# Experts add their rows to the residual rows in memory; targets' scores stored as contiguous rows

## The edit

The expert results are no longer stored apart: each scatter adds its rows to the residual rows in memory, and waits until the scatter before it has landed. Empty slots add to 512 spare rows. The stage behind only loads those sums, norms them and stores the norm. The array of separate results and that of the residual rows before the experts are gone. The target scores of rows1 and walk1 are stored by head as contiguous rows: rows1 collects them, turns them once at its end and stores one block per head; walk1 computes each tile's row by two more small products.

```diff
@@ Plan.clear
+            act.dma_start(dram["x2"][NODE_ROWS:NODE_ROWS + TRASH, :].rearrange("(p r) w -> p (r w)", p=128),
+                          nil[:, 0:TRASH // 128 * D]).then_inc(agg_clear, 16)
@@ SecondRows
+        self.er_row = [ph.sb(f"n_er{k}", [1, TILE]) for k in range(2)]
...
-        sp.dma_start(self.erd[bass.ds(row, TILE), :], self.z[k][:, D + 2:D + 3]).then_inc(self.landed[k], 16)
+        sp.dma_start(self.erd[:, bass.ds(row, TILE)], self.er_row[k][:, :]).then_inc(self.landed[k], 16)
...
+        act.activation(self.er_row[k][:, :], self.psZ[0:1, 512 - TILE:512], ACT.Copy)
...
-            last = pe.matmul(self.psZ[:, 0:D + 2], self.hT[:, hf, :], self.Waug[:, hf, :], start=hf == 0, stop=hf == HALVES - 1)
+            pe.matmul(self.psZ[:, 0:D + 2], self.hT[:, hf, :], self.Waug[:, hf, :], start=hf == 0, stop=hf == HALVES - 1)
+        for hf in range(HALVES):
+            last = pe.matmul(self.psZ[0:1, 512 - TILE:512], self.Waug[:, hf, D + 1:D + 2], self.hT[:, hf, :],
+                             start=hf == 0, stop=hf == HALVES - 1)
@@ PostRows
-        self.x1d, self.hd, self.mask, self.tile = dram["x1"], dram["h"], keep["mask"], keep["seqtile"]
+        self.x1d, self.hd, self.mask, self.tile = dram["x2"], dram["h"], keep["mask"], keep["seqtile"]
@@ edge_walk
-    er_line = dram["er2" if H == 2 else "er1"].rearrange("(o n) h -> o (n h)", o=1)
+    er_line = dram["er2" if H == 2 else "er1"].rearrange("(o h) n -> o (h n)", o=1)
...
-                    dve.tensor_copy(er[:, :, PT], erA[:, bass.ds(n0 * H, H)])
-                window = erA[:, bass.ds(n0 * H, WIN * H)].rearrange("p (n h) -> p n h", h=H)
+                    for h in range(H):
+                        dve.tensor_copy(er[:, h, PT:PT + 1], erA[:, bass.ds(n0 + h * NA, 1)])
                 for h in range(H):
-                    dve.tensor_tensor(picked[:, :, :], S0[k % HOTS][:, :, :], window[:, :, h].unsqueeze(1).to_broadcast(wide), ALU.mult)
+                    window = erA[:, bass.ds(n0 + h * NA, WIN)]
+                    dve.tensor_tensor(picked[:, :, :], S0[k % HOTS][:, :, :], window.unsqueeze(1).to_broadcast(wide), ALU.mult)
@@ attention_rows
-        parts = [ph.sb(f"parts{k}", [NT, CT, H]) for k in range(2)]
-        zero = ph.sb("zero", [WIN, H])
+        parts = ph.sb("parts", [NT, H, CHUNKS * CT])
+        er_rows = ph.sb("er_rows", [H * CHUNKS * CT, NT])
...
-                    sp.dma_start(chunk_rows(erd, c), parts[k][:, :, :]).then_inc(store[k], 16)
-                    sp.wait_ge(store[k], i * 32 + 32)
+                    sp.wait_ge(store[k], i * 16 + 16)
                     sp.sem_inc(stored2, 1)
+            sp.wait_ge(er_copied, 1)
+            for hd in range(H):
+                sp.dma_start(erd[hd:hd + 1, 0:NP].rearrange("o (c n) -> (o c) n", n=NT),
+                             er_rows[hd * CHUNKS * CT:(hd + 1) * CHUNKS * CT, :]).then_inc(er_landed, 16)
+            sp.wait_ge(er_landed, 16 * H)
...
+            act.wait_ge(er_turned, 1)
+            act.activation(er_rows[:, :], psE[:, 0:NT], ACT.Copy).then_inc(er_copied, 1)
...
+            pe.wait_ge(er_done, CHUNKS)
+            pe.transpose(psE[:, 0:NT], parts[:, :, :].rearrange("p h c -> p (h c)"), ident[0:NT, 0:NT]).then_inc(er_turned, 1)
...
-                er = z[k][:, :, :].rearrange("p t (h w) -> p t h w", w=HS)[:, :, :, HS - 1]
-                dve.tensor_copy(parts[k][:, :, :], er)
+                er = z[k][:, :, :].rearrange("p t (h w) -> p h t w", w=HS)[:, :, :, HS - 1]
+                dve.tensor_copy(parts[:, :, bass.ds(c * CT, CT)], er)
@@ dispatch
-            pool.iota(trashi[:, :], pattern=[[128, SLOT_COLS + 4]], base=2 * NP + 1, channel_multiplier=1)
+            pool.iota(trashi[:, :], pattern=[[0, (SLOT_COLS + 4) * 128 // TRASH], [128, TRASH // 128]], base=NODE_ROWS + 1,
+                      channel_multiplier=1)
...
-            dve.tensor_tensor(pad[:, :], pad[:, :], who[:, :], ALU.add)
             dve.tensor_tensor(second[:, :], who[:, :], second[:, :], ALU.subtract)
+            dve.drain()
+            dve.tensor_tensor(pad[:, :], pad[:, :], second[:, :], ALU.add)
@@ experts
-            def scatter(b, k):
+            def scatter(b, k, others):
                 pool.wait_ge(y_ready, b + 1)
+                pool.wait_ge(store[1 - k], others * (16 * BT) + 16 * BT)
                 pool.sem_inc(pair, 1)
                 for t in range(BT):
                     pool.indirect_dma_start(
-                        out=dram["ys"], out_offset=bass.IndirectOffsetOnAxis(ap=home[k][:, t:t + 1], axis=0),
-                        in_=y[k][:, t, :], in_offset=None).then_inc(store[k], 16)
+                        out=dram["x2"], out_offset=bass.IndirectOffsetOnAxis(ap=home[k][:, t:t + 1], axis=0),
+                        in_=y[k][:, t, :], in_offset=None, compute_op=ALU.add).then_inc(store[k], 16)
...
-                    scatter(i * 2 + k, k)
+                    scatter(i * 2 + k, k, i + k)
             for k in range(2):
-                scatter(m * 2 + k, k)
+                scatter(m * 2 + k, k, m + k)
@@ combine, replaced by second_norm
-def combine(nc, io, keep, dram):
...
+def second_norm(nc, io, keep, dram):
+    DEEP = 4
+    with Phase(nc, "norm2") as ph:
+        x2 = [ph.sb(f"x2{k}", [NT, CT, D]) for k in range(DEEP)]
+        h2 = [ph.sb(f"h2{k}", [NT, CT, D + 1]) for k in range(DEEP)]
         stats, rstd = ph.sb("stats", [NT, CT, 6]), ph.sb("rstd", [NT, CT])
         mv = [ph.sb(f"mv{k}", [NT, CT, 2]) for k in range(2)]
+        x2_in = [ph.sem(f"x2_in{k}") for k in range(DEEP)]
+        h2_landed = [ph.sem(f"h2_landed{k}") for k in range(DEEP)]
+        x2_used, var_ready, std_ready, h2_ready, tick = (ph.sem(n) for n in ("x2_used", "var_ready", "std_ready", "h2_ready", "tick"))
         block = ph.block()
         @block.sync
         def _(sp):
+            for c in range(CHUNKS):
                 sp.wait_ge(h2_ready, c + 1)
                 sp.sem_inc(tick, 1)
+                sp.dma_start(chunk_rows(dram["h2"], c), h2[c % DEEP][:, :, :]).then_inc(h2_landed[c % DEEP], 16)
+            for k in range(DEEP):
+                sp.wait_ge(h2_landed[k], 16 * len(range(k, CHUNKS, DEEP)))
         @block.gpsimd
         def _(pool):
+            for c in range(CHUNKS):
+                if c >= DEEP:
+                    pool.wait_ge(x2_used, c - DEEP + 1)
+                pool.dma_start(x2[c % DEEP][:, :, :], chunk_rows(dram["x2"], c)).then_inc(x2_in[c % DEEP], 16)
         @block.scalar
         def _(act):
+            for c in range(CHUNKS):
                 act.wait_ge(var_ready, c + 1)
+                act.activation(mv[c % 2][:, :, 1:2], mv[c % 2][:, :, 1:2], ACT.Sqrt).then_inc(std_ready, 1)
         @block.vector
         def _(dve):
+            for k in range(DEEP):
                 dve.memset(h2[k][:, :, D:D + 1], 1.0)
+            def measure(c):
+                dve.wait_ge(x2_in[c % DEEP], c // DEEP * 16 + 16)
+                layer_norm_stats(dve, x2[c % DEEP], stats, mv[c % 2])
                 dve.drain().then_inc(var_ready, 1)
+            def scale(c):
                 dve.wait_ge(std_ready, c + 1)
+                if c >= DEEP:
+                    dve.wait_ge(h2_landed[c % DEEP], c // DEEP * 16)
+                normalise(dve, h2[c % DEEP][:, :, 0:D], x2[c % DEEP], mv[c % 2], rstd)
                 dve.drain().then_inc(h2_ready, 1)
+                dve.sem_inc(x2_used, 1)
+            measure(0)
+            for c in range(CHUNKS):
+                if c + 1 < CHUNKS:
+                    measure(c + 1)
+                scale(c)
@@ program
-        "z2": scratch("z_two_heads", [NP, AGG_W + 4]), "er2": scratch("er_two_heads", [NA, 2]),
-        "z1": scratch("z_one_head", [NODE_ROWS, D + 3]), "er1": scratch("er_one_head", [NODE_ROWS, 1]),
+        "z2": scratch("z_two_heads", [NP, AGG_W + 4]), "er2": scratch("er_two_heads", [2, NA]),
-        "x1": scratch("x1", [NODE_ROWS, D]), "x2": scratch("x2", [NODE_ROWS, D]), "h2": scratch("h2", [NODE_ROWS, D + 1]),
-        "h": scratch("h", [NODE_ROWS, D]), "ys": scratch("y_tokens", [2 * NP + SLOTS + 512, D]),
+        "x2": scratch("x2", [NODE_ROWS + TRASH, D]), "h2": scratch("h2", [NODE_ROWS, D + 1]),
+        "h": scratch("h", [NODE_ROWS, D]),
```

More of the change, by code:

```diff
@@ L60 @@
 SLOT_COLS = SLOTS // 128
+TRASH = 2 * BLOCK
+assert (SLOT_COLS + 4) % (TRASH // 128) == 0
 CAPACITY = float(-(-N * 5 // (4 * EXPERTS)))
@@ L179, in __init__ @@
         pieces = [(r, min(r + 1280, NODE_ROWS)) for r in range(0, NODE_ROWS, 1280)]
-        CLEARS = len(pieces) + 2
+        CLEARS = len(pieces) + 3
         def clear(act):
@@ L1219, in attention_rows @@
         z = [ph.sb(f"z{k}", [NT, CT, RW]) for k in range(2)]
-        parts = [ph.sb(f"parts{k}", [NT, CT, H]) for k in range(2)]
-        zero = ph.sb("zero", [WIN, H])
+        parts = ph.sb("parts", [NT, H, CHUNKS * CT])
+        er_rows = ph.sb("er_rows", [H * CHUNKS * CT, NT])
+        zero = ph.sb("zero", [H, WIN])
```

(41 more changed lines are left out.)

## The program it belongs to

```python
x = x + gat2(relu(gat1(layernorm(x))))       # two heads, then one; softmax over each target's edges
x = x + experts(layernorm(x))                # top 2 of 8 experts: gelu(h @ W1 + b1) @ W2 + b2, summed
x = x + mean_layer(layernorm(x))             # weighted mean over edges, two products, layer norm
x = x + two_experts(layernorm(x))            # one pair of experts for all rows, layer norm
# in gat: e = leaky_relu(el[src] + er[dst]); er is the target's score, one per node and head
```

## Where the time went without the edit

| | before |
|---|---|
| median of 3 runs | 4407.91 us |
| the profiled execution's own time | 4420.1 us |
| its span | 4418.4 us |
| PE busy | 2875.3 us (65%) |
| POOL busy | 2626.3 us (59%) |
| DVE busy | 2070.5 us (47%) |
| ACT busy | 1638.6 us (37%) |
| bytes moved | 598.77 MB, mean 136 GB/s |

### Profiler output for the unedited kernel

How to read it: one execution, slowest core, us unless ns; L and a number is a source line. 1 busy time by engine, 2 the same in 40 slices (tenths; PEclk the granted TensorE clock), 3 DMA queues, 4 the chain that set the end, 5 groups by cost and what they waited for, 6 DMA issues and landing times. The chain is left out here.

```text
span 4418.4 us, 61829 instructions
## 1 busy us (share of the span) xinstructions
PE 2875.3 (65%) x11722; PEld 1810.7 (41%) x11722; DVE 2070.5 (47%) x6161; ACT 1638.6 (37%) x4965; POOL 2626.3 (59%) x2692
## 2 busy tenths in 40 slices
PE   5256566666625666666664999706676667673999
PEld 3133333333313333333333888603444444442666
DVE  5467777777715555655556122172323232323222
ACT  2133333333323444444440333204554555552223
POOL 1377777777627777777750445417777777770121
PEclk9577777778867777777776999957887878786999
DMA  6667777776634555555541666595555555552111
GB/s 176 173 122 121 124 126 124 121 128 123 106 88 133 138 139 137 140 137 136 142 107 51 202 218 223 181 275 141 149 143 150 143 149 142 149 136 68 43 57 56
DMA packets 365077, 598.77 MB, mean 136 GB/s; under 512 B 85628, under 2 KB 257706, under 8 KB 363658
## 3 DMA queue, kind: packets, MB, share of 16 engines
q0 software_dynamic: 132640, 374.21, 37.4%
q1 hardware_dynamic: 196106, 184.44, 13.7%
q10 hardware_dynamic: 36160, 38.56, 2.9%
HBM read 487.65 MB, written 109.30 MB: 135 GB/s over the span
## 5 line engine op out<-in xcount | busy, mean ns | idle before, releaser
L816 POOL DMA_INDIRECT walk_rows<-z_one_head,walk_idx x784 | 763.6, 974 | 328.5 <-issue 227.6
L816 POOL DMA_INDIRECT walk_rows<-z_two_heads,walk_idx x784 | 786.6, 1003 | 286.1 <-issue 227.7
L1952 POOL DMA_INDIRECT walk_rows<-h,walk_idx x784 | 745.1, 950 | 263.8 <-issue 236.8
L2097 PE MATMUL walk_ps_part<-walk_rows,walk_whot 128*80 128x257 f32 x1568 | 516.2, 468 | 311.6 <-DMA walk_rows<-h,walk_idx 249.6
L956 PE MATMUL walk_ps_part<-walk_rows,walk_whot 128*80 128x257 f32 x1568 | 549.4, 486 | 0.0
L919 PE MATMUL walk_ps_row_scores<-keep_ident,walk_rows 128*32 128x128 f32 (+1 forms) x98 | 35.4, 361 | 786.4 <-DMA walk_rows<-z_two_heads,walk_idx 443.0
L956 PE MATMUL walk_ps_part<-walk_rows,walk_hot 128*80 128x258 f32 x1568 | 502.6, 451 | 0.0
L2097 PEld LDWEIGHTS walk_ps_part<-walk_rows,walk_whot 128*80 128x80 f32 x1568 | 265.6, 184 | 490.5 <-issue 454.7
L919 PEld LDWEIGHTS walk_ps_row_scores<-keep_ident,walk_rows 128*32 128x32 f32 (+1 forms) x98 | 9.8, 100 | 827.4 <-issue 827.4
L956 PEld LDWEIGHTS walk_ps_part<-walk_rows,walk_whot 128*80 128x80 f32 x1568 | 264.7, 188 | 136.5 <-issue 98.0
L956 PEld LDWEIGHTS walk_ps_part<-walk_rows,walk_hot 128*80 128x80 f32 x1568 | 249.6, 174 | 108.4 <-issue 55.1
(11 more groups left out here) (377 smaller groups left out, 5123.0 us busy)
## 6 DMA issues: line engine op xcount, KB each, us to landing
exp_w<-in_ffn_W SPq DMA_DIRECT2D x108, 512.0 KB
agg<-walk_window ACTq DMA_DIRECT2D x198, 80.3 KB
walk_n_agg<-agg SPq DMA_DIRECT2D x104, 128.5 KB, 2.7
x<-walk_n_x SPq DMA_DIRECT2D x104, 128.0 KB, 3.0
h<-walk_n_h SPq DMA_DIRECT2D x104, 128.0 KB, 2.7
walk_rows<-z_two_heads,walk_idx POOLq DMA_INDIRECT x784, 4.8
walk_rows<-z_one_head,walk_idx POOLq DMA_INDIRECT x784, 3.0
comb_ya<-y_tokens POOLq DMA_DIRECT2D x28, 448.0 KB, 8.2
```

Source lines behind the costliest of these rows:

```text
L816: pool.indirect_dma_start(out=Z[k // 2][:, k % 2 * GROUP_TILES + t, :], out_offset=None, in_=table, in_offset=bass.IndirectOffsetOnAxis(ap ...
L1952: pool.indirect_dma_start(out=Z[k // 2][:, k % 2 * GROUP_TILES + t, :], out_offset=None, in_=table, in_offset=bass.IndirectOffsetOnAxis(ap ...
L2097: last = pe.matmul(P[k % 2][0:WIN, 0:HW], S[k % HOTS][:, t, :], Z[k // 2][:, k % 2 * GROUP_TILES + t, :], start=t == 0, stop=t == GROUP_TI ...
```

## Timing with the edit

The kernel now needs 1.6% less time.

The changed kernel takes 4338.53 us (median of 4 runs, 4329.91 to 4352.85) against 4410.84 us (4400.53 to 4421.76) measured beside it: ratio 0.9836, 95% interval 0.9818 to 0.9854. That is 72 us less where 40 were forecast, and just under the lower end of the range, 4345 us.

What follows compares the result with a forecast made beforehand. The prediction took VectorE to bound the stage replacing combine, TensorE to pace the experts and GpSimd's gather issue the walks. Sum: 4408 - 52 (combine) + 10 (experts) + 2 (scores), about 4368 us, range 4345 to 4425 us.

Steps and rivals of the forecast that it cites:

- Combine: Stage behind the experts: reading one array and writing one hands the limit to VectorE, about 67 us instead of 119, 52 saved.
- Experts: Expert stage: each adding scatter waits for the one before and lands 1 to 2 us later, perhaps 10 us lost.
- Scores: First stage and first walk: scores as rows remove small pieces, but GpSimd's gather issue paces the walks; 0 to 4 us lost.
- serial tail: End of the first stage: transpose, copy and store of the scores in series, within the 0 to 4 us lost.
- The other side: Expert stage: an adding scatter landing in 9 us costs 135 us, kernel near 4490 us; chance of slower 0.17.
- strided windows: First walk, follow-up rival: VectorE's strided windows held GpSimd's issue back; restoring them gives about 4377 us; no chance given.
- TensorE's granted clock: First walk, follow-up rival: the clock held GpSimd's issue back; column restored, kernel stays about 4338 us; no chance given.

## Looking back

### Why the prediction was wrong: scores stored in pieces of 4 and 8 bytes held up other transfers

**The main cause of the size of the gain** is the part that was taken for worthless. Storing the targets' scores as contiguous rows, put alone into the kernel before, made it 39 us faster (4374.67 against 4413.89 us, interval of the ratio 0.9893 to 0.9932). Undoing one line of it, the first walk's store of 128 scores as a column of 4-byte pieces, took the changed kernel from 4338.53 to 4382.87 us and its first walk from 1075.6 to 1123.2 us. Spread 64 bytes apart, as many such pieces cost that walk 9 us. The rest of the 72 us, 33 by medians, comes from experts that add in memory and a norm that reads one array: in the traces about 50 us won in combine less 13 lost in the expert stage.

**Combine: right.** It was to save 52 us, since it moved 31.4 MB at about 305 GB/s, and the stage in its place moves 12.5 MB and is paced by VectorE at some 4 us a chunk. (The traces have 32.2 and 12.9 MB, which changes little.) It went from 118.7 to 68.5 us, at 4.2 us a chunk: 50 us.

**Experts: right in size, by luck.** 10 us were to be lost because an adding scatter lands 1 to 2 us later, for which no row stood. The stage lost 12.7 us. The landing, counted from the issue's start, hardly changed, 4.9 to 5.2 us, but the adding scatter's issue on GpSimd grew from 997 to 1602 ns, and its bytes went out in more packets: 13,568 of 1 KB in the stretch below, one for each row, where the plain scatter's carried four rows each. Transfers from 2400 to 2820 us after the change (busy tenths, the queue of gathers and scatters, the scatter):

```profile
DMA  8878978978978978978877977977877878888942
...
q0 software_dynamic: 20064, 27.01, 34.0%
...
x<-exp_y,exp_home POOLq DMA_INDIRECT x106, 5.2
```

Over the like stretch before (2450 to 2860 us) that queue moved the same 27.01 MB with 18.5% of the engines' time; now it takes 34.0%. GpSimd did wait 37.8 us for landings, but what TensorE lost is a wait for loads: idle time ahead of its first product that a bias load, issued with the weights, ended went from 5.0 to 16.9 us, 12 us in all. That the busier transfer engines brought them late is read from these rows; no run took it apart.

**Scores: wrong, the step that failed.** The forecast counted thousands of small pieces off the queues as worth nothing, "but the walks are paced by GpSimd's gather issue", and added 0 to 4 us for a serial tail. Three things were missed:

- A store of 128 neighbouring pieces of 4 bytes looked like 0.5 KB. It took 8.8 us to land, and other transfers took longer beside it: with the column the gathers' queue held 64.0% of the engines' time, with the row 41.8%. The same pieces 64 bytes apart left it at 40.9%. For the first stage's pieces of 8 bytes no run tried them apart.
- The walk has a stretch that no gather paces. Behind the last gather, stores must land before loads and before the next stage; it went from 90.8 to 71.5 us with the row, and back to 93.8 us with the column. The first stage is not paced by gathers either: 148.1 us to its end with rows, 168.8 us with pieces put back.
- Even the gathering stretch gained 20 us, since GpSimd's issue went from a mean of 1003 to 977 ns (1005 with the column). These 20 us are waits behind VectorE: an issue that begins while VectorE multiplies two operands in on-chip memory to pick the scores ends 0.82 us after that product. 122 of the 123 issues over 1.05 us before overlapped such a product, and the issues that began during one took 44 us beyond their usual 0.95 us before, 23 after and 44 with the column. The Trainium skill's page "SBUF — State Buffer" ("SBUF: two separate sides") says that such a VectorE operation and a GpSimd operation that reads SBUF block each other on a shared port pair, whichever starts first holding it. The traces agree for the issue that starts second; they show no block the other way, since the 131 products that began while an issue ran took 824 ns in the trace before and the other 59 took 830. Only the store differed in the run with the column, so the pieces brought issues and products together more often; by which way was not tried.

The serial tail cost half a microsecond: from ScalarE's last copy of scores to the walk's first gather it is 28.0 us after and 27.5 before, since table work on VectorE ran beside it.

**The other side: not met.** An adding scatter needing 9 us would have cost 135 us; it needs 5.2 us.

**A rival that fell:** that the strided windows VectorE read in the first walk, not the stores, held GpSimd back. With those windows put back together with the first stage's pieces, the walk took 1078.1 us, as without them.

**A rival that is not a cause of its own:** TensorE's granted clock. Averaged over the first walk it was 0.76 of full speed before, 0.81 after and 0.78 with the column put back, each between its two levels of 1.2 and 2.4 GHz. But with the column only the store differed from the changed kernel, so the clock went along with the store; what share of the 48 us passed through it, no run separates.

### What to carry to other kernels

A store's price is not in its bytes alone: look for transfers whose contiguous piece is a few bytes, and at the landing times of whatever is issued next to them, also those of other queues. A column of per-row scalars was cheaper here made a row by TensorE or a transpose than written in neighbouring pieces, even at the price of extra products. And when a stage is said to be paced by one engine, look at its start and its end separately, where here landings set the time, and at what lengthens that engine's own instructions.

### What the hardware showed that was not expected

A store of 128 pieces of 4 bytes for each of its 49 tiles cost the first walk 48 us, about 1 us per tile, where the pieces lay side by side (in place of a row), and 9 us where they lay 64 bytes apart (beside it); one of 128 pieces of 512 bytes cost 5 us. The Trainium skill's page "DMA: Bandwidth & Descriptors" ("Specifications") says that transfers under 512 bytes do a read-modify-write. The difference of 4 to 7 us between spread pieces of 4 and 512 bytes, from one execution each, would agree with it; the far larger one between neighbours and spread pieces of the same size is not in that sentence, and only the runs show it.

In the packets' own records the small pieces are invisible: the median 4-byte packet is listed with 9 ns. Their cost stands in the packets of others. Between 400 and 1150 us a gather's packet took 408 ns on average before and 263 after, with medians of 162 and 171 ns.

An indirect scatter that adds costs GpSimd 1602 ns per issue where a plain one costs 997 ns, and lands only 0.3 us later, counted from the issue's start; its packets carry one row of 1 KB, where the plain one's carry four.

A gather issue of GpSimd that began during VectorE's product of two on-chip operands ended 0.82 us after that product; one that was running when a product began kept its 0.95 us.
